# Making the recurrence's weights from two differences, keys first

## The diff under test

The order of the six products becomes k, k, v, v, r, r; which bank holds which product follows from it. VectorE makes two differences per chunk instead of four exponent arguments: w + o - k and u + k - o. With a maximum m of a and b, a - m is -relu(b - a) and b - m is -relu(a - b), so ScalarE makes each pair of weights from one difference by Relu with scale 1 and -1, then Exp with scale -1. The differences lie in the unused second halves of two arrays. The sums are split into three functions, so that chunk 1's sums are issued ahead of chunk 0's last product. GpSimd's product with r now waits for r's copy, which is the last to be made.

```diff
-        KVR = [("k", 0), ("r", 0), ("r", 1), ("k", 1), ("v", 0), ("v", 1)]
+        def wkv_difference(which):
+            return arr(2 + which)[:, SEQ:2 * SEQ]
+        KVR = [("k", 0), ("k", 1), ("v", 0), ("v", 1), ("r", 0), ("r", 1)]
...
-            pe.wait_ge(s("kvr_read"), kvr_done["r", 1])
+            pe.wait_ge(s("kvr_read"), kvr_done["v", 0])
             modulations(range(1, 4), 6)
...
-            def wkv_exponentials(c):
-                for i, k in enumerate((0, 1, 3, 2)):
-                    act.wait_ge(s("wkv_in"), 4 * c + i + 1)
-                    x = wkv_temp(k)[:, tok(c)]
-                    act.activation(x, x, ACT.Exp).then_inc(s("wkv_exp"), 1)
-            for n in range(4):
-                kvr_copy(n)
-            wkv_exponentials(0)
+            def wkv_weights(c, which):
+                of = 4 * c + 2 * which
+                x = wkv_difference(which)[:, tok(c)]
+                plus, minus = (wkv_temp(2 * which + k)[:, tok(c)] for k in ((1, 0), (0, 1))[which])
+                act.wait_ge(s("wkv_in"), 2 * c + which + 1)
+                act.activation(plus, x, ACT.Relu).then_inc(s("wkv_relu"), 1)
+                act.activation(minus, x, ACT.Relu, scale=-1.0).then_inc(s("wkv_relu"), 1)
+                act.wait_ge(s("wkv_relu"), of + 1)
+                act.activation(plus, plus, ACT.Exp, scale=-1.0).then_inc(s("wkv_exp"), 1)
+                act.wait_ge(s("wkv_relu"), of + 2)
+                act.activation(minus, minus, ACT.Exp, scale=-1.0).then_inc(s("wkv_exp"), 1)
+            kvr_copy(0)
+            kvr_copy(1)
+            wkv_weights(0, 0)
+            kvr_copy(2)
+            wkv_weights(0, 1)
+            kvr_copy(3)
+            wkv_weights(1, 0)
+            wkv_weights(1, 1)
             for n in range(4, 6):
                 kvr_copy(n)
-            wkv_exponentials(1)
...
                 link(dve.tensor_tensor_scan(after, wdecay.to_broadcast([P, CH]), k[:, part], o_[:, c * CH:c * CH + 1] if c else LOWEST,
                                             ALU.add, ALU.max))
-                dve.scalar_tensor_tensor(out=x0, in0=before, scalar=wdecay, in1=after, op0=ALU.add,
+                dve.scalar_tensor_tensor(out=wkv_difference(0)[:, part], in0=before, scalar=wdecay, in1=k[:, part], op0=ALU.add,
                                          op1=ALU.subtract).then_inc(s("wkv_in"), 1)
-                dve.tensor_tensor(x1, k[:, part], after, ALU.subtract).then_inc(s("wkv_in"), 1)
-                link(dve.scalar_tensor_tensor(out=x2, in0=k[:, part], scalar=u, in1=before, op0=ALU.add, op1=ALU.max))
-                dve.scalar_tensor_tensor(out=x3, in0=k[:, part], scalar=u, in1=x2, op0=ALU.add, op1=ALU.subtract
-                                         ).then_inc(s("wkv_in"), 1)
-                dve.wait_ge(s("wkv_in"), 4 * c + 3)
-                dve.tensor_tensor(x2, before, x2, ALU.subtract).then_inc(s("wkv_in"), 1)
+                dve.scalar_tensor_tensor(out=wkv_difference(1)[:, part], in0=k[:, part], scalar=u, in1=before, op0=ALU.add,
+                                         op1=ALU.subtract).then_inc(s("wkv_in"), 1)
...
-                dve.wait_ge(s("wkv_exp"), 4 * (c + 1))
+                dve.wait_ge(s("wkv_exp"), 4 * c + 2)
                 dve.wait_ge(s("kvr_read"), kvr_done["v", c])
                 link(dve.tensor_tensor(y_, x1, v[:, part], ALU.mult))
                 dve.tensor_tensor_scan(p_[:, past], x0, y_, p_[:, c * CH:c * CH + 1] if c else 0.0, ALU.mult, ALU.add)
                 link(dve.tensor_tensor_scan(q_[:, past], x0, x1, q_[:, c * CH:c * CH + 1] if c else 0.0, ALU.mult, ALU.add))
+                dve.wait_ge(s("wkv_exp"), 4 * c + 4)
                 link(dve.tensor_tensor(x0, x2, p_[:, part], ALU.mult))
                 dve.wait_ge(s("wkv_tv"), c + 1)
                 dve.tensor_tensor(x0, x0, x4, ALU.add).then_inc(s("wkv_num"), 1)
                 link(dve.tensor_tensor(x2, x2, q_[:, part], ALU.mult))
                 link(dve.tensor_tensor(x2, x2, x3, ALU.add))
-                link(dve.reciprocal(x1, x2))
+
+            def wkv_quotient(c):
+                link(dve.reciprocal(t1[:, tok(c)], t2[:, tok(c)]))
+
+            def wkv_output(c):
+                part = tok(c)
                 dve.wait_ge(s("wkv_tr"), c + 1)
-                dve.tensor_tensor(y_, x0, x1, ALU.mult).then_inc(s("wkv"), 1)
+                dve.tensor_tensor(y[:, part], t0[:, part], t1[:, part], ALU.mult).then_inc(s("wkv"), 1)
             for c in range(NCH):
                 wkv_exponents(c)
-            for c in range(NCH):
-                wkv_sums(c)
+            wkv_sums(0)
+            wkv_quotient(0)
+            wkv_sums(1)
+            wkv_output(0)
+            wkv_quotient(1)
+            wkv_output(1)
...
                 pool.wait_ge(s("wkv_num"), c + 1)
+                pool.wait_ge(s("kvr_read"), kvr_done["r", c])
```

## The program it belongs to

```python
k, v, r = xk @ W_key.T, xv @ W_value.T, xr @ W_receptance.T   # token-shifted mixes of h
sr = sigmoid(r)
w = -exp(time_decay)
def step(carry, kv_t):
    p, q, o = carry                      # start: 0, 0, -1e38
    kt, vt = kv_t
    no = maximum(o, u + kt)
    A, Bc = exp(o - no), exp(u + kt - no)
    y = (A * p + Bc * vt) / (A * q + Bc)
    no2 = maximum(w + o, kt)
    A2, B2 = exp(w + o - no2), exp(kt - no2)
    return ((A2 * p + B2 * vt, A2 * q + B2, no2), y)
x = x + ga * ((sr * wkv) @ W_output.T)
```

## Baseline

| | us |
|---|---|
| time, median of 3 (lowest, highest) | 615.94 (615.32, 617.57) |
| profiled execution, its own time | 613.61 |
| its span on the slowest core | 611.8 |
| busy PE / DVE / ACT / POOL | 471.3 / 387.9 / 242.0 / 58.0 |
| DVE busy in 33.00 to 54.00 us | 20.59 |
| PE busy in 33.00 to 54.00 us | 2.46 |

### One profiled run, no edit

The page is one execution under the profiler, slowest core; times in us unless marked ns, Lnnn a source line. Parts: engine busy times, 40 slices in busy tenths (PEclk is TensorE's granted clock), DMA queues, the critical chain, the costliest instruction groups (busy, mean ns, idle before and its releaser), DMA issues.

```text
span 611.8 us, 8682 instructions; the slowest of 8 cores (602.0 to 611.8 us)
## 1 busy us (share of the span) xinstructions
PE 471.3 (77%) x3380; PEld 225.4 (37%) x3380; DVE 387.9 (63%) x785; ACT 242.0 (40%) x362; POOL 58.0 (9%) x100
## 2 busy tenths in 40 slices
PE   2932668657964688999998879999964678999984
PEld 2421424326523334343334454434432222333332
DVE  5899564563546769887731155546569498999603
ACT  3410224212021235675767221222222405888861
POOL 1021101020010110000000010000004000110100
PEclk9965579765988579999979669999987696999996
DMA  8400000921507840000000636100002757000000
GB/s 222 131 1 0 1 0 0 258 104 41 102 0 185 177 53 3 2 3 3 2 2 3 138 82 188 55 1 0 0 19 78 229 85 124 3 3 1 3 2 9
DMA packets 23919, 35.37 MB, mean 58 GB/s; under 512 B 2862, under 2 KB 16886, under 8 KB 23598
## 3 DMA queue, kind: packets, MB, share of 16 engines
q1 hardware_dynamic: 23878, 34.82, 23.6%
HBM read 27.39 MB, written 7.27 MB: 57 GB/s over the span
## 4 chain that ended last, share of the span: by engine, by line
PE 53%; DVE 22%; issue 8%; ACT 7%; DMA 5%; SPq 2%; POOL 2%; POOLq 0%; ACTq 0%; DVEq 0%
PE ps L688 9%; DVE mcol L1266 5%; PE ps L670 5%; PE ps L934 5%; PE ps L925 5%; PE ps L936 4%; ACT work L1088 4%; PE ps L645 4%; DMA kd<-work 2%; PE ps L700 2%; DVE stats L1327 2%; PE ps L884 2%; DMA ks<-kd 2%; DVE xn L1338 2%; PE ps L871 2%
## 5 line engine op out<-in xcount | busy, mean ns | idle before, releaser
L1266 DVE TENSOR_REDUCE mcol<-ps 128x2 f32<-128x1024 f32 (+3 forms) x160 | 164.1, 1061 | 41.8 <-PE ps L629 23.7
L1088 ACT ACTIVATE work<-ps 128x1024 f32<-128x1024 f32 (+3 forms) x160 | 141.4, 897 | 77.3 <-PE ps L629 41.3
L688 PE MATMUL ps<-work 128*32 128x256 f32 (+2 forms) x1216 | 94.2, 386 | 4.7 <-ACT xn L1070 4.5
L645 PE MATMUL ps<-ks,qs 48*128 48x512 bf16 (+4 forms) x320 | 61.8, 386 | 20.3 <-DMA ks<-kd 11.3
L670 PE MATMUL ps<-qs,ks 51*128 51x256 bf16 (+2 forms) x448 | 61.0, 317 | 4.0 <-DMA qs<-mpart 1.6
L1740 POOL TENSOR_TENSOR rstd<-var,mhalf 128x4 f32<-128x4 f32 (+1 forms) x21 | 21.7, 1033 | 266.3 <-DVE var L1333 220.1
L1606 DVE TENSOR_TENSOR work<-work,ps 128x512 f32<-128x512 f32 x32 | 21.9, 685 | 32.6 <-PE ps L936 29.4
L728 PE MATMUL ps<-ident,xn 128*128 128x128 f32 x72 | 19.2, 422 | 30.3 <-DVE xn L1338 29.8
L1210 ACT ACTIVATE work<-ps 128x512 f32<-128x512 f32 x32 | 18.9, 597 | 59.3 <-PE ps L934 59.3
L670 PEld LDWEIGHTS ps<-qs,ks 51*128 51x128 bf16 (+1 forms) x448 | 17.0, 95 | 64.4 <-issue 41.2
L629 PE MATMUL ps<-half 64*128 64x128 bf16 x512 | 39.6, 241 | 0.0
(11 more groups left out here) (256 smaller groups left out, 631.5 us busy)
## 6 DMA issues: line engine op xcount, KB each, us to landing
work<-gates SPq DMA_DIRECT2D x22, 256.0 KB, 6.6
work<-in_vpad SPq DMA_DIRECT2D x2, 2048.0 KB, 16.3
w<-in_w SPq DMA_DIRECT2D x1, 3072.0 KB, 22.4
kd<-work SPq DMA_DIRECT2D x6, 384.0 KB, 3.2
ks<-kd SPq DMA_DIRECT2D x6, 384.0 KB, 8.3
kd<-work SPq DMA_DIRECT2D x6, 256.0 KB, 3.4
ks<-kd SPq DMA_DIRECT2D x8, 192.0 KB, 4.7
work<-in_wmod SPq DMA_DIRECT2D x1, 1152.0 KB
```

What stands on the lines that cost most here:

```text
L645: last = pe.matmul(ps[:, 2 * a.buffer[use] + half, 0:keys], q_stack(a, qt // a.otiles)[rows, at, qt % a.otiles * P:(qt % a.otiles + 1) * P ...
L688: last = pe.matmul(ps[row:row + STRIP, AV_BANK, lo:hi], v[:, unit // a.maps, kt + j, sl], pslots[:, k % PSLOTS, sl % HALVES, j * a.qwidth ...
L1088: act.activation(pslots[:, k % PSLOTS, :, f:CH], ps[:, buffer:buffer + 2, f:CH], ACT.Exp).then_inc(s(n + "_exp"), 1)
L1266: dve.tensor_reduce(columns[:, i % 2, :, duo, qt % a.otiles, pc], ps[:, buffer:buffer + 2, 0:keys], AX.X, ALU.max).then_inc(s(n + "_mx"), 1)
```

## Measured

New time over old: 0.9911, so faster.

The kernel after takes 608.92 us, the median of 16 runs (606.38 to 615.43), against 615.10 us for the kernel before, run 16 times beside it. The ratio is 0.9911, 95% interval 0.9885 to 0.9936, which is 5.5 us of 615.1. The forecast was 610.9 us.

A forecast was written before the change was run, and what follows sets the result against it. VectorE was taken to bound the first layer's recurrence: sums 5.6 us earlier, 1 us saved and 1 to 2 us added by GpSimd, so its end comes 5 us earlier and the rest keeps its length: 610.9 us, range 608.0 to 614.0.

The forecast's parts named there:

- VectorE bounds the recurrence, and what follows keeps its length: First layer's recurrence: VectorE works almost without pause from 20.93 to 54.36 us; everything after its last product keeps its length.
- The sums start 5.6 us earlier, at 5.97 us from the first key copy: First layer's recurrence: with early second keys and fewer VectorE operations, the sums start near 26.9 instead of 32.54 us.
- The forecast's arrivals: First layer's recurrence: second keys ready at about 22.6 us, value copy of chunk 0 ending near 26.7 us.
- fewer operations and early keys: First layer, ahead of the sums: second keys one product behind the first, 2.6 us of VectorE per chunk; 5.6 us earlier.
- No table load is added by the ramps: ScalarE's weights: sixteen activations replace eight exponentials; one 1.28 us load goes, and Sigmoid's comes after the exponentials.
- GpSimd's products, which hold VectorE's operations while they run, shift by 1 us saved and 1 to 2 us added: Recurrence's sums: a VectorE product beside GpSimd took 1.64 instead of 0.69 us; 1 us saved, 1 to 2 us added.
- the term for the later Sigmoid: Sums: Sigmoid copied near 35.5 us moves GpSimd's product into the second chunk's first product and scans; 1 to 2 us added.
- The feared way to a slower kernel: Recurrence: GpSimd blocks second chunk's scans (3 us), ramps need four 1.28 us loads; 8.1 us lost, about 618.5 us; slower 0.03.

The follow-up runs named there:

- run 16: Not a label but a count, from "run 16 times": the unchanged kernel before, run 16 times beside the kernel after, 615.10 us.

## Afterwards

### Why the prediction was right, and where one step missed

The main cause: because its operations are fewer and its keys, values and weights all come sooner, VectorE, which bounds the first layer's recurrence, begins the sums (the product of a weight and the values, the scans of p and q and what follows) 6.0 us earlier, at 5.98 instead of 11.99 us after ScalarE's first key copy in the mean of the cores. It loses 0.4 us of that in the sums, and its last product ends 5.6 us earlier (28.23 instead of 33.80 us). The medians are 615.10 and 608.92 us, and the ratio of 0.9911 (0.9885 to 0.9936) is 5.5 us.

- **VectorE bounds the recurrence, and what follows keeps its length: held.** From the last product to the end of the span the cores took 552.3 us before and 551.3 us after in the mean; the 1 us is not separated from none, as the same mean was 550.1 to 555.4 us over the executions of all kernels here.
- **The sums start 5.6 us earlier, at 5.97 us from the first key copy: held.** On the same core it was 11.61 before and 5.94 us after; the forecast's 2.6 us per chunk for a scan and two differences was met (23.16 to 28.40 us for two chunks, 5.24 us). Of the 5.67 us on this core about 4.2 us are the six operations fewer, 1.07 us is GpSimd's hold of the last exponent argument (1.76 instead of 0.69 us before, now gone from here), and the rest is the wait for the second keys. The forecast's arrivals were near: the second keys were copied 2.10 us after the first, forecast 1.7, and the copy of the first values ended 5.41 us after the first key copy's start, forecast 5.8. That was 0.53 us before VectorE wanted them, so little room was left.
- **Why it is 6 us: the prediction put fewer operations and early keys into one step, and the runs show that they pay in full only together.** With the differences but the old order on both engines the sums began at 10.50 us; with the new order but four exponent arguments at 11.10 us, and that kernel's ratio was 0.9989 (0.9964 to 1.0013). In the first VectorE has less to do and on one core waits 3.13 us for the second keys and 1.32 us for the values, whose copy stands behind a table load and two exponentials; in the second the keys are there and it has no time for them. Between the first and the kernel after, three gates go one by one: putting the copies of r behind all weights, with the load of Exp's table gone from the path, moved the start from 10.50 to 9.06 us, the second keys in second place to 7.82 us, the values in third place to 5.98 us.
- **No table load is added by the ramps: held.** With the differences and the old order the ramps came after the Sigmoid copies of r with no load between, and the next load, of 1.28 us, stood ahead of the first exponential, not ahead of a ramp. In the kernel after no load stands among the ramps and exponentials at all. The Trainium skill, page "ScalarE: Activation LUTs", section "Table sets: the hidden batching unit", says that cheap functions such as relu are in every set. This trace agrees.
- **GpSimd's products, which hold VectorE's operations while they run, shift by 1 us saved and 1 to 2 us added: right in sum, wrong in place, so the sum came near (0.4 us longer) by luck.** The step that missed is the term for the later Sigmoid, which was said to move GpSimd's product into the second chunk's first product and scans. The first chunk's last sum was no longer held (0.69 instead of 1.64 us), and the second chunk's first product lost only 0.29 us, its scans nothing. What the forecast did not see is that GpSimd's first product, ready when the first chunk's weights are, now falls on the first chunk's second scan: 2.24 instead of 1.20 us. Before, it held the last exponent argument for 1.07 us, so this hold did not go, it moved. The sums take 22.21 instead of 21.82 us on the profiled core. With GpSimd's products left out of the kernel after they take 19.94 us and the scan 1.20 us.
- **The split of the sums** was given no gain, and the runs show none: with chunk 0's last product put back ahead of chunk 1's sums the stretch was 28.26 us in the mean, against 28.23 us.
- **The size.** The forecast was 5.0 us off 615.94 us. The stretch gave 5.3 us on the profiled core and 5.6 us in the mean, since on other cores VectorE had also waited up to 1.25 us for the second keys, the fourth product in line. The kernel before, run again beside the new one, was at 615.10 us, 0.8 us lower. These two make 1.4 of the 2.0 us between 610.9 and 608.92 us, and the rest is below what these runs separate.

The feared way to a slower kernel, four table loads on the path and 3 us of blocked scans in the second chunk, did not come: there is one load, behind the weights, and GpSimd holds VectorE for 2.27 us in the whole recurrence. Before it was 2.95 us: 1.88 us in the sums and 1.07 us at the last exponent argument.

### What to carry to other kernels

Where one engine bounds a stretch and is fed by a sequence of products, cutting its work and reordering its inputs are one change: look up, for each input, when it arrives against when the shortened engine will want it, as either half alone may be worth little (here the differences alone 0.6 us and the order alone 0.9 us of the stretch, against 5.6 us from both). Group the copies that use another activation function (here the Sigmoid of r) behind the exponentials when no earlier reader needs them: here, with the differences in place and TensorE's order as before, that alone moved the start of the sums from 10.50 to 9.06 us. And a product that is moved to GpSimd to relieve VectorE can hold VectorE nearly as long as it would have taken there: four such products held it for 2.27 us, and four of its own at 0.69 us are 2.76 us, an estimate from this kernel's rows.

### What the runs showed of the hardware

Scans are held by GpSimd as well as plain products. On the profiled core of the kernel after, GpSimd's product of 30.03 to 31.41 us stood beside a scan that began at 30.26 us and took 2.24 us, and a scan of this line takes 1.20 us with GpSimd's products left out. It works both ways: GpSimd's product takes 1.26 us when free and 2.08 us when it starts during one of VectorE's scans. GpSimd's timeline of the kernel whose TensorE makes the values last, core 4:

```profile
33.45 2.08 POOL L1773 TENSOR_TENSOR work<-work 128x512 f32<-128x512 f32 x1 [19.06 <-ACT work L1151]
40.06 1.26 POOL L1777 TENSOR_TENSOR work<-work 128x512 f32<-128x512 f32 x1 [4.53 <-ACT work L1137]
```

VectorE's scan there ran from 33.27 us for 1.20 us, undisturbed, and its next product was held to 1.58 us. VectorE's reciprocal, with one input, is not held: before the change it took 3.35 us both in chunk 0, from 39.35 us beside a GpSimd product of 38.73 to 40.44 us, and in chunk 1, with GpSimd idle. GpSimd's and then VectorE's timeline of the kernel before:

```profile
38.73 1.71 POOL L1752 TENSOR_TENSOR work<-work 128x512 f32<-128x512 f32 x1
```

```profile
39.35 3.35 DVE L1473 RECIPROCAL work<-work 128x512 f32<-128x512 f32 x1
...
50.28 3.35 DVE L1473 RECIPROCAL work<-work 128x512 f32<-128x512 f32 x1
```

The Trainium skill, page "SBUF — State Buffer", section "Who interferes with whom", says that a VectorE instruction with two SBUF inputs contends with a GpSimd instruction that reads SBUF, and that the order of issue decides who blocks. The traces agree: the held products ended about 0.55 us and the held scan 1.09 us after GpSimd's product did, which is most of their own 0.69 and 1.20 us, and GpSimd's product took 2.08 us where VectorE's scan had come first.
